# Narrower stationary operands for the pairwise grams of a DLRM tower, and their stores and loads on two queues

### What is the reference?

```python
e = stack([tbl_f[ids[:, f]] for f in range(26)])        # (512, 26, 128), 26 table look-ups
combined = concatenate([e, dense_x[:, None, :]])         # (512, 27, 128)
interact = einsum('bfd,bgd->bfg', combined, combined)    # one 27x27 gram for each batch row
z = interact[:, TRIU_I, TRIU_J]                          # 351 pairs above the diagonal
h = concatenate([z, dense_x])                            # (512, 479)
h = maximum(h @ W_top1 + b_top1, 0)                      # 479 -> 512
h = maximum(h @ W_top2 + b_top2, 0)                      # 512 -> 256
y = h @ W_top3                                           # (512, 1)
```

### What was edited?

- For tiles 0 to 2 the stationary operand of a gram has 27 + 26 = 53 columns, for the last tile 32 + 26 = 58, instead of 64. `xt` is split so that the slots of tiles 0 to 2 lie 27 apart, and those of the last tile 32 apart as before.
- Tiles 1 and 2 are moved to SBUF as tile 0 was (both strips of a bank in one copy of 128 partitions), and stored in four parts of 26 rows, two issued by SyncE and two by ScalarE. The last tile's strips have 26 rows, in a buffer that is cleared first.
- Of tile 2's nine loads of pairs SyncE issues five and ScalarE four.
- On TensorE one group of transposes of tile 2 moves ahead of `grams(1)`, and `layer_2(0, 1)` and the last group of tile 2 ahead of `grams(2)`. On ScalarE `round_table(11)` goes ahead of `move_look_ups(4)`; on VectorE the one-hots and the remainders of tables 9 to 11 are interleaved otherwise; the pads are cleared later, for the last tile alone. `move_look_ups` writes the two parts of `xt` in separate copies.

```diff
-BOTH = [t < 1 for t in range(TILES)]
+BOTH = [t < LAST for t in range(TILES)]
...
+BY_SP = range(4, NI)
...
-        xt = sb("xt", [P, TILES, P, FP])
+        xt_front = sb("xt_front", [P, LAST, P, SLOTS])
+
+        xt_last = sb("xt_last", [P, P, FP])
+        xt = [xt_front[:, t] for t in range(LAST)] + [xt_last]
...
+        def store_grams(eng, t, strips):
+
+            eng.wait_ge(gram_dve, MOVED[t + 1])
+            eng.wait_ge(gram_act, MOVED[t + 1])
+            for strip in strips:
+                a, h = divmod(strip, PAIR)
+                rows = PAIR * FP * a + SLOTS * h
+                eng.dma_start(grams_stored[t][ROWS * strip:ROWS * (strip + 1), :],
+                              gram_pair[rows:rows + ROWS, h, :, :]).then_inc(gram_stored, 16)
+
+        def load_pairs(eng, t, columns):
+            eng.wait_ge(gram_stored, 16 * STORES[t + 1])
+            if t >= 2:
+
+                eng.wait_ge(h1_ready, 2 * (t - 1))
+            stored_rows = grams_stored[t].rearrange("(s f) c -> f s c", s=S)
+            for i in columns:
+                eng.dma_start(zt[t % 2][START[i]:START[i + 1], :, :, :].rearrange("q s j r -> q s (j r)"),
+                              stored_rows[0:HEIGHTS[i], :, J * R * i:J * R * (i + 1)]).then_inc(zt_loaded[t % 2], 16)
...
-            def turn_grams(t):
-
-                sp.wait_ge(gram_dve, MOVED[t + 1])
-                sp.wait_ge(gram_act, MOVED[t + 1])
-                if BOTH[t]:
-                    for strip in range(S):
-                        rows = slice(FP * strip, FP * (strip + 1))
-                        sp.dma_start(grams_stored[t][rows, :], gram_pair[rows, strip % PAIR, :, :]).then_inc(gram_stored, 16)
-                else:
-                    sp.dma_start(grams_stored[t], gram).then_inc(gram_stored, 16)
-                sp.wait_ge(gram_stored, 16 * STORES[t + 1])
-                if t >= 2:
-
-                    sp.wait_ge(h1_ready, 2 * (t - 1))
-                stored_rows = grams_stored[t].rearrange("(s f) c -> f s c", s=S)
-                for i in reversed(range(NI)):
-                    sp.dma_start(zt[t % 2][START[i]:START[i + 1], :, :, :].rearrange("q s j r -> q s (j r)"),
-                                 stored_rows[0:HEIGHTS[i], :, J * R * i:J * R * (i + 1)]).then_inc(zt_loaded[t % 2], 16)
-
             for t in range(LAST):
-                turn_grams(t)
+                store_grams(sp, t, (0, 1))
+                load_pairs(sp, t, reversed(range(NI)) if t < LAST - 1 else reversed(BY_SP))
...
-                pe.wait_ge(pads_ready, 1)
+                if t == LAST:
+                    pe.wait_ge(pads_ready, 1)
...
-                            mm = pe.matmul(bank_a[PAIR * FP * a:PAIR * FP * (a + 1), q, PAIR * SLOTS * r:PAIR * SLOTS * (r + 1)],
-                                           xt[:, t, p:p + PAIR, :], xt[:, t, p:p + PAIR, 0:SLOTS], start=True, stop=True)
+
+                            rows = (SLOTS if BOTH[t] else FP) + ROWS
+                            mm = pe.matmul(bank_a[PAIR * FP * a:PAIR * FP * a + rows, q, PAIR * SLOTS * r:PAIR * SLOTS * (r + 1)],
+                                           xt[t][:, p:p + PAIR, :].rearrange("d p f -> d (p f)")[:, 0:rows],
+                                           xt[t][:, p:p + PAIR, 0:SLOTS], start=True, stop=True)
...
+            turn_groups(2, range(0, 1))
 
             grams(1)
-            turn_groups(2, range(0, 2))
+            turn_groups(2, range(1, 2))
             layer_1(0, True)
-            turn_groups(2, range(2, GROUPS[2]))
+            turn_groups(2, range(2, GROUPS[2] - 1))
             layer_2(0, 0)
+            layer_2(0, 1)
+            turn_groups(2, range(GROUPS[2] - 1, GROUPS[2]))
 
             grams(2)
-            layer_2(0, 1)
...
-            may_write_grams(eng, t)
+            eng.wait_ge(gram_cleared, 1)
             for n, (b, e) in enumerate(PIECES[t]):
                 eng.wait_ge(gram_ready, PIECES_READY[t] + n + 1)
                 for strip in strips:
-                    rows = slice(FP * strip, FP * (strip + 1))
+                    rows = slice(FP * strip, FP * strip + ROWS)
                     src = bank_a[rows, b:e, 0:RQ * PAIR * SLOTS].rearrange("p b (r h g) -> p h b g r", h=PAIR, g=SLOTS)
                     last = eng_copy(gram[rows, :, RQ * b:RQ * e].rearrange("p g (b r) -> p b g r", r=RQ), src[:, strip % PAIR])
...
-            def rest_of_table(k, half):
+            def rest_of_table(k, part, parts=2):
 
                 n, source = SPLITS.index(k), table_rows(k)
-                width = source.shape[1] // 2
-                cols = slice(width * half, width * (half + 1))
+                width = source.shape[1]
+                cols = slice(width * part // parts, width * (part + 1) // parts)
 
                 dve.wait_ge(hi_ready, n + 1)
                 rest = dve.tensor_tensor(table_lo[(k - 1) % TABLE_RING][:, cols], source[:, cols],
                                          table_hi[(k - 1) % TABLE_RING].bitcast(F32)[:, cols], ALU.subtract)
-                if half == 1:
+                if part == parts - 1:
...
+            def clear_pads():
+                dve.memset(xt_last[:, :, SLOTS:], 0.0).then_inc(pads_ready, 1)
+
+            def clear_gram():
+
+                may_write_grams(dve, LAST)
+                dve.memset(gram, 0.0).then_inc(gram_cleared, 1)
...
-            dve.memset(xt[:, :, :, SLOTS:], 0.0).then_inc(pads_ready, 1)
...
-            rest_of_table(9, 0)
+            rest_of_table(9, 0, 3)
             make_hot(4, range(2, 4))
-            rest_of_table(9, 1)
+            rest_of_table(9, 1, 3)
             make_hot(4, range(4, 6))
+            rest_of_table(9, 2, 3)
+            make_hot(4, range(6, 7))
+            make_hot(5, range(0, 1))
             rest_of_table(10, 0)
-            make_hot(4, range(6, 7))
+            make_hot(5, range(1, 2))
             rest_of_table(10, 1)
-            make_hot(5, range(0, 2))
             rest_of_table(11, 0)
             rest_of_table(11, 1)
-            make_hot(5, range(2, 3))
+            make_hot(5, range(2, 6))
             move_groups(dve, copy, xt_dve, 1, range(0, 2))
-            make_hot(5, range(3, 5))
             move_both(dve, copy, gram_dve, 0, (0, 2))
-            make_hot(5, range(5, 9))
+            make_hot(5, range(6, 9))
             make_hot(6, range(0, 3))
             move_groups(dve, copy, xt_dve, 1, range(2, GROUPS[1]))
             make_hot(6, range(3, 9))
             make_hot(7, range(0, 10))
-
-            move_strips(dve, copy, gram_dve, 1, (0, 1))
-            move_groups(dve, copy, xt_dve, 2, range(0, 2))
+            clear_pads()
+            move_groups(dve, copy, xt_dve, 2, range(0, 1))
+
+            move_both(dve, copy, gram_dve, 1, (0, 2))
+            move_groups(dve, copy, xt_dve, 2, range(1, 2))
             move_h1(0)
-            move_groups(dve, copy, xt_dve, 2, range(2, GROUPS[2]))
+            move_groups(dve, copy, xt_dve, 2, range(2, GROUPS[2] - 1))
             move_h2(0)
-
-            move_strips(dve, copy, gram_dve, 2, (0, 1))
+            move_groups(dve, copy, xt_dve, 2, range(GROUPS[2] - 1, GROUPS[2]))
...
+            move_both(dve, copy, gram_dve, 2, (0, 2))
...
+            clear_gram()
...
-                    cols = slice((a - first) * P, (b - first) * P)
-                    bank = looked_up_bank(u)[:, 0:len(fs), cols]
-                    act.copy(xt[:, a:b, :, k + 1:k + 1 + len(fs)],
-                             bank.rearrange("d k (t p) -> d t p k", p=P)).then_inc(embedded, 1)
+                    bank = looked_up_bank(u)[:, 0:len(fs), 0:unit_width(u)].rearrange("d k (t p) -> d t p k", p=P)
+                    slots = slice(k + 1, k + 1 + len(fs))
+                    e = min(b, LAST)
+                    last = act.copy(xt_front[:, a:e, :, slots], bank[:, a - first:e - first])
+                    if b == TILES:
+                        last = act.copy(xt_last[:, :, slots], bank[:, LAST - first])
+                    last.then_inc(embedded, 1)
...
+            round_table(11)
             move_look_ups(4)
-            round_table(11)
             make_hot(5, 5)
             move_both(act, copy, gram_act, 0, (1, 3))
+            store_grams(act, 0, (2, 3))
             move_groups(act, copy, xt_act, 1, range(0, 2))
             make_hot(6, 5)
             move_look_ups(5)
             move_groups(act, copy, xt_act, 1, range(2, GROUPS[1]))
             move_look_ups(6)
             move_look_ups(7)
-
-            move_strips(act, copy, gram_act, 1, (2, 3))
-            move_groups(act, copy, xt_act, 2, range(0, 2))
+            move_groups(act, copy, xt_act, 2, range(0, 1))
+
+            move_both(act, copy, gram_act, 1, (1, 3))
+            store_grams(act, 1, (2, 3))
+            move_groups(act, copy, xt_act, 2, range(1, 2))
             move_h1(0)
-            move_groups(act, copy, xt_act, 2, range(2, GROUPS[2]))
-
-            move_strips(act, copy, gram_act, 2, (2, 3))
```

(18 more changed lines are left out.)

### What does the profiler show before the change?

How to read it: one execution, slowest core, us unless ns; L and a number is a source line. 1 busy time by engine, 2 the same in 40 slices (tenths; PEclk the granted TensorE clock), 3 DMA queues, 4 the chain that set the end, 5 groups by cost and what they waited for, 6 DMA issues and landing times.

```text
span 102.5 us, 2501 instructions
## 1 busy us (share of the span) xinstructions
PE 98.1 (96%) x1007; PEld 85.6 (84%) x1007; DVE 67.2 (66%) x137; ACT 54.7 (53%) x87; POOL 61.6 (60%) x67
## 2 busy tenths in 40 slices
PE   5999999999999999999999999999999699998992
PEld 5945888868878888899989999999999699957980
DVE  4999899599899999359979457236421223286211
ACT  4495597897977968487343256036414104363030
POOL 2777777777777788777777777777777700000000
DMA  2999979989597699622542422652354300000000
GB/s 40 332 361 400 350 269 273 313 272 332 94 280 297 135 402 372 144 59 53 154 120 65 116 60 58 220 129 57 98 184 103 76 26 0 6 0 0 6 0 1
DMA packets 8761, 16.03 MB, mean 156 GB/s; under 512 B 3821, under 2 KB 4845, under 8 KB 8750
## 3 DMA queue, kind: packets, MB, share of 16 engines
q1 hardware_dynamic: 6686, 11.68, 34.2%
q0 software_dynamic: 1920, 3.94, 15.0%
q10 hardware_dynamic: 144, 0.26, 1.1%
HBM read 14.54 MB, written 1.33 MB: 155 GB/s over the span
## 4 chain that ended last, share of the span: by engine, by line
PE 85%; DMA 5%; DVE 3%; SPq 3%; issue 1%; ACT 1%; DVEq 0%
PE bank_a L360 14%; PE bank_a L362 13%; PE bank_a L399 13%; PE bank_m L440 8%; PE bank_m L360 7%; PE bank_m L362 6%; PE bank_t L379 5%; PE bank_m L324 4%; DMA grams<-raws 4%; PE bank_a L352 4%; PE bank_m L454 4%; DVE raws L574 3%; SPq L289 3%; PE bank_m L430 2%; PE bank_t L463 2%; DMA raws<-grams 1%
## 5 line engine op out<-in xcount | busy, mean ns | idle before, releaser
L315 POOL DMA_INDIRECT x<-in_table,ids_sb x60 | 60.9, 1015 | 19.4 <-issue 16.8
L584 DVE TENSOR_SCALAR hot_dve<-id_rows,row_id 128x1024 fp32r<-128x1024 int16 (+3 forms) x63 | 32.4, 567 | 0.1
L360 PE MATMUL bank_a<-hot_dve,table_hi 128*128 128x512 f32 x52 | 20.9, 401 | 0.0
L362 PE MATMUL bank_a<-hot_dve,table_lo 128*128 128x512 f32 x52 | 20.3, 391 | 0.0
L594 DVE TENSOR_TENSOR table_lo<-raws,table_hi 128x512 fp32r<-128x512 f32 (+1 forms) x22 | 15.5, 718 | 4.6 <-ACT table_hi L736 4.6
L399 PE MATMUL bank_a<-xt 128*64 128x54 f32 x512 | 15.8, 223 | 0.0
L399 PEld LDWEIGHTS bank_a<-xt 128*64 128x64 f32 x512 | 15.3, 138 | 0.5 <-issue 0.2
L574 DVE COPY raws<-bank_a 32x216 f32<-32x216 f32 (+7 forms) x25 | 9.9, 407 | 7.5 <-PE bank_a L399 7.2
L736 ACT CAST table_hi<-raws 128x1024 fp32r<-128x1024 f32 (+1 forms) x11 | 12.2, 1108 | 3.5 <-DMA raws<-in_table 3.5
L440 PE MATMUL bank_m<-raws,w1p_sb 128*128 128x128 f32 x96 | 12.5, 277 | 1.3 <-DMA raws<-grams 0.8
L712 ACT COPY raws<-bank_a 32x216 f32<-32x216 f32 (+6 forms) x24 | 8.7, 375 | 8.8 <-PE bank_a L399 6.2
(11 more groups left out here) (50 smaller groups left out, 102.3 us busy)
## 6 DMA issues: line engine op xcount, KB each, us to landing
raws<-in_table SPq DMA_DIRECT2D x8, 512.0 KB, 5.7
raws<-in_table SPq DMA_DIRECT2D x3, 640.0 KB, 4.4
x<-in_table,ids_sb POOLq DMA_INDIRECT x60, 3.8
grams<-raws SPq DMA_DIRECT2D x2, 432.0 KB
id_rows<-in_onehot_ids SPq DMA_DIRECT2D x3, 256.0 KB, 6.5
w1p_sb<-in_w_pairs SPq DMA_DIRECT2D x1, 768.0 KB
whole<-in_table SPq DMA_DIRECT2D x2, 256.0 KB, 4.3
w_sb<-in_w SPq DMA_DIRECT2D x1, 512.0 KB
```

What stands on the lines that cost most here:

```text
L315: pool.indirect_dma_start(x[t % 2][:, s - min(K_OF[t % 2::2]), :], None, tables[f][:, :], bass.IndirectOffsetOnAxis(ap=ids_sb[:, t, f:f + ...
L360: pe.matmul(to, table_hi[(k - 1) % TABLE_RING][:, cols], hot[:, i * width:(i + 1) * width], start=(c == 0), stop=False)
L362: mm = pe.matmul(to, table_lo[(k - 1) % TABLE_RING][:, cols], hot[:, i * width:(i + 1) * width], start=False, stop=(c == CHUNKS[u] - 1))
L584: dve.tensor_scalar(hot_dve[n % RING_DVE][:, 0:width], id_rows[u][:, :], row_id[CHUNKS[u]][:, c:c + 1], None, ALU.is_equal).then_inc(hot_d ...
```

### How long did it take before?

| | before |
|---|---|
| median of 3 runs | 104.15 us (103.83 to 104.37) |
| the profiled execution's time | 104.28 us |
| its span, granted TensorE clock | 102.5 us, 1.000 |
| TensorE busy, matmul / weight load | 98.1 us (96%) / 85.6 us (84%) |
| VectorE, ScalarE, GpSimd busy | 67.2, 54.7, 61.6 us |
| grams, matmul instructions | 512 in four stages, 15.8 us busy |
| TensorE's share of the chain that ended last | 85% (DMA 5%, VectorE 3%, SyncE's queue 3%) |

### Did it help?

New time over old: 0.9835, so faster.

The changed kernel took 102.89 us (median of 20 runs, 101.72 to 105.60), the kernel before 104.21 us (20 runs, 103.68 to 105.11). The ratio is 0.9835, 95% interval 0.9807 to 0.9862: about 1.7 us faster. Ratios here leave out the runs that count as slow, by being over 1.5% above the fastest of their kernel, which are five of the changed kernel's (103.33 to 105.60 us, four of them at a granted clock of 1.000) and none of the kernel before's, so that the medians of all runs, 1.3 us apart, show a smaller gain. The changed kernel's times scatter more than those before, 101.7 to 104.2 us without the one of 105.6. Its profiled execution took 103.21 us with a span of 101.4 us (before 104.28 and 102.5), at a granted clock of 1.000.

The account below looks back on a forecast made before the run. TensorE was taken to bound the stages touched: 104.15 - 2.4 (grams) + 0.2 (tile 1's pairs, ScalarE's queue) = about 102.0 us, put at 102.2 us for load overheads that don't scale. Range 101.2 to 103.9 us.

Parts of the forecast that it names:

- The gram stages: Tiles' gram matmuls on TensorE: stationary load is the limit, 3.21 us at 53 columns, 3.52 us at 58, -2.4 us.
- on TensorE's path: Gram stages: TensorE bounds the stages touched, so all of the -2.4 us shortens its path.
- allowance for loads that don't scale: Gram matmuls: load overheads independent of columns, allowed for by saying 102.2 us instead of about 102.0 us.
- Stores, loads and order: Everything beside the gram matmuls: tile 2's wait unchanged, tile 1's pairs and ScalarE's queue +0.2 us, pads and strips 0.
- tile 1's pairs: Loads behind slower stores: they arrive close to their use; with ScalarE's queueing, +0.2 us.
- loss of cover for the pairs: After tile 2's grams: layer_2(0, 1), eight matmuls or 0.9 us, moves ahead and no longer covers the loads.
- The wait for tile 2's pairs: Tile 2's grams to layer 1: 9.6 us becomes about 8.7 us, cover shrinks, wait stays near 0.8 us: 0.
- that queue: ScalarE's work queues behind four load issues; together with tile 1's late pairs, +0.2 us.
- Smaller strips, later clearing of the pads: Strips and the pads cleared at the start are off the path: 0.

### Why was the prediction nearly right, and where it was not?

**The gram stages: right, and the main cause.** The prediction took the load of the stationary operand as the limit and expected 3.21 us with 53 columns and 3.52 us with 58, from 3.88 us with 64: 2.4 us in all. The traces have 3.29 and 3.55 us, 2.1 us in all. It had scaled the whole time with the columns. The four widths that were run show a part that doesn't scale:

| stationary columns | one gram stage | for each matmul |
|---|---|---|
| 64 | 3.88 us | 30.3 ns |
| 58 | 3.55 us | 27.7 ns |
| 53 | 3.29 us | 25.7 ns |
| 32 | 3.17 us | 24.8 ns |

From 64 to 53 columns each column costs 4.6 / 11 = 0.42 ns, and some 3.6 ns stay. From 53 to 32 columns, 21 fewer, only 0.9 ns are gained. The prediction's allowance for loads that don't scale, two tenths of a microsecond, was about right. That the narrower operand is the cause of the measured 1.7 us is shown from both sides: 58 columns alone, in the kernel before, gave a ratio of 0.9904 (0.9867 to 0.9941), and the whole change with 64 columns put back was no faster than the kernel before, ratio 1.0049 (1.0016 to 1.0083).

The prediction also put the whole of that gain on TensorE's path. With 58 columns alone it was not: tile 2's grams began 0.05 us earlier although the two stages ahead of them were 0.65 us shorter, as TensorE's weight loads then waited longer for VectorE's one-hots and for a gather. In the whole change, against the same kernel with 64 columns, tile 2's grams began 1.08 us earlier for 1.17 us of shorter stages. Its other order of one-hots, transposes and layers may be what keeps TensorE supplied; no run has 53 columns in the old order.

The Trainium skill, "TensorE: Matmul & The Clock Gate", section on the back-to-back issue gap, states a floor of about 25 ns for free sizes of 1 to 64. The 24.8 ns at 32 columns agree with it; no run here varied the moving operand, so what sets that floor stays open: an estimate from the moving operand, 54 / 128 of 112 ns shared by two column halves, gives 23.6 ns and lies nearly as close. The same page's section on LDWEIGHTS puts a load at its columns divided by 1.2, in ns, which would be, as an estimate, 53 ns for 64 columns. The measured distance from one load and matmul to the next is 30.3 ns, with 0.42 ns for each column. The two agree if the loads of the two column halves run side by side, half of 53 ns each, and not if they follow one another; no run here has one half alone, so that stays open.

**Stores, loads and order: mis-sized, and for other reasons than given.** The prediction gave +0.2 us to all that is not the stationary operand. With 64 columns put back, the whole change was 0.5% slower than the kernel before, 0.5 us (0.2 to 0.9). The step that failed is where it looked for that cost. It named tile 1's pairs, arriving late behind slower stores. They were no trouble: no wait for them is in the trace, and the last of their loads was issued at 68.16 us, 3.7 us ahead of their first use at 71.86 us.

What it missed in the trace is a wait of 0.65 us in front of tile 2's grams. The last group of transposes is copied by VectorE in 0.57 us, and the grams read that copy. Before, the eight matmuls of `layer_2(0, 0)`, 0.9 us, stood between the two; after, nothing does. The prediction had followed `layer_2(0, 1)` only as a loss of cover for the pairs behind the grams, and not asked what stood just ahead of the grams. With that one product moved back between the transposes and the grams, the wait was gone, and the ratio 0.9782 (0.9732 to 0.9832) against 0.9835 (0.9807 to 0.9862): about as large as the wait, though the intervals overlap. It missed a smaller one too: with three transposes in place of six ahead of layer 2, the sixteen matmuls of that layer took 2.05 us instead of 1.78, held by ScalarE's first-layer result. That these two are the 0.5 us isn't shown: the profiled execution with 64 columns has the same waits and was no slower than the one before. And the 0.5 us were measured with 64 columns; with 53 the same order may cost less.

**The wait for tile 2's pairs: 0.4 us too short, and under another name.** The prediction had 8.7 us from the grams' end to the pairs in place and a remaining wait of about 0.8 us. The trace has 9.1 us: 5.3 to the first load (5.6 predicted), 1.92 for the issues (1.80) and 80.68 - 78.82 = 1.86 us from SyncE's last issue to the pairs' first use, where the 1.25 us of before were assumed. The wait is 1.15 us, and it is for ScalarE's second-layer result, because ScalarE waits for the stores to land, issues four loads and copies a group of tile 3 first; for the pairs only the weight load waits, 0.26 us. In the kernel before the same result of ScalarE held a weight load for 0.20 us. The prediction had seen that queue and given it no time of its own. Read alone, the row would blame ScalarE's loads. With all nine loads given to SyncE the wait for ScalarE vanished and one of 1.68 us for the pairs came in its place, ratio 0.9927 (0.9889 to 0.9966). So the split of the loads is worth 0.7 us (by the medians of all runs) to 1.0 us (by the ratios), and its queueing is mostly hidden behind the transfer.

**Smaller strips, later clearing of the pads: no visible loss**, as predicted. From the end of tile 3's grams to the end of the chain both kernels take 10.25 us, and the 2.19 us clearing at the start was not on the chain of the kernel before. The larger copies have tile 2's results in SBUF 0.6 us after its grams, where it was 1.0 us before.

**Range and time.** 102.2 us was predicted, with 101.2 to 103.9 us. The median was 102.89 us; by the ratio it is 0.9835 x 104.21 = 102.5 us. The sum of the runs' parts, 2.1 us from the stages less 0.5 us for the rest, is 1.6 us; measured were 1.7 us by the ratio and 1.3 us by the medians.

### What carries over to other kernels?

For streams of small matmuls, each with a stationary operand of its own, compute the distance from one to the next by the chain, and compare it with what the moving operand would need; what is left may be the stationary load, and then unused stationary columns cost time until another floor is met. When a product is moved in TensorE's order, look at both places: what it covered where it stood, and what it stood in front of. A wait that bears one engine's name may hide another that ends just as late; giving that engine's work back for one run tells which of the two is worth something.

### What did the runs show of the hardware?

- A gram matmul of 128 rows and 54 moving columns, two column halves in turn, takes 30.3, 27.7, 25.7 and 24.8 ns at 64, 58, 53 and 32 stationary columns: 0.42 ns for each column down to 53, and a floor somewhere below.
- A float32 matmul instruction of 384 moving columns with a single stationary one follows the last after 0.32 us, 0.83 ns for each moving column.
- ScalarE's issue of a store is not always short. In the kernel after, this view of the stores' issues (duration ns min/median/max) has one of 1.95 us beside a median of 0.4 us, while SyncE's stay below 0.4 us there:

```profile
L249 ACTq DMA_DIRECT2D grams<-raws x6: 314/399/1949, 47.1 to 72.6; - x6
L249 SPq DMA_DIRECT2D grams<-raws x6: 308/348/391, 47.1 to 72.6; - x6
```

It is tile 2's second store. With layer_2(0, 1) moved, with all loads on SyncE, and with 64 columns, ScalarE's longest was 1.53, 1.65 and 1.00 us; in the last of these SyncE had one of 1.01 us as well. The cause was not looked for. From that store's issue to the loads it took 3.50, 3.70 and 4.28 us where the issue itself took 1.53, 1.65 and 1.95 us, so that the issue makes up about half of the difference, and such a difference can move the end by as much; this may be why the changed kernel scatters more, but no run shows it.
